# Graph attention, two layers on one core: closing merge restructured, last batch of steps shortened

### What is the reference?

```python
xw = (x @ W).reshape(N, 8, 16)
e = leaky_relu(a_s[src] + a_d[dst], 0.2)          # edges and one self loop for every node
p = exp(e - segment_max(e, dst)[dst])
alpha = p / (segment_sum(p, dst)[dst] + 1e-16)
out = segment_sum(xw[src] * alpha, dst) + bias
x = x + relu(out)
```

### Which lines change?

`merge` for the second layer is replaced by `finish`. The rows `own`, the input `x` and the bias are loaded whole, by three transfers put behind the last load of SyncE's queue in the second edge stage. The factors of all 49 windows are worked out by one sequence of operations; the division goes into the factors. Each of the 7 rounds is then five wide VectorE operations and a store from one of two buffers. In both edge stages, steps past 586 are left out of the last batch, and the loops over batches end one turn earlier, with more batches written out after them (VectorE's were all written out before).

```diff
-BATCHES = -(-(GROUPS + WINDOWS - 1) // NG)
-TURNS = BATCHES // RING
+STEPS = GROUPS + WINDOWS - 1
+BATCHES = -(-STEPS // NG)
+TURNS = BATCHES // RING - 1
...
+    def holds(self, q):
+
+        return not isinstance(self.no, int) or self.no * NG + q < STEPS
...
 def later(b, q, n, do, *more):
...
-    if at.exists():
+    if at.holds((q + n) % NG):
...
-                    for q in range(NG):
+                    for q in filter(b.holds, range(NG)):
...
             run(sp, load)
+            if not edge:
+                sp.dma_start(t.own1[:, :, :], lay.table.rearrange("(w p) d -> p w d", p=P)).then_inc(t.last_in, 16)
+                sp.dma_start(t.x1[:, :].rearrange("p (w d) -> p w d", d=D), lay.x_in.rearrange("(w p) d -> p w d", p=P)).then_inc(t.last_in, 16)
+                sp.dma_start(t.bias1[:, :], bc(io.bias1, P, D)).then_inc(t.last_in, 16)
...
-                    if cc:
+                    if cc and cc.holds(q):
                         sums(cc, q)
...
-                for q in range(NG):
+                for q in filter(b.holds, range(NG)):
                     need = needed(b.no * NG + q)
...
-                if cc:
+                if cc and cc.holds(q):
                     add_sums(cc, q)
...
                 if c and q == 4:
-                    weigh_rows(c, 1)
+                    if c.holds(1):
+                        weigh_rows(c, 1)
                     rescale(c)
...
-                    if edge and b.exists():
+                    if edge and b.holds(q):
                         weigh(b, q)
...
-                    if edge and b.exists():
+                    if edge and b.holds(q):
                         reduce(b, q)
...
+def finish(nc, kit, io, t, lay):
...
+            for r in range(CHUNKS):
+                sp.wait_ge(made, r + 1)
+                at, full = r * CH * P, CH if r < CHUNKS - 1 else CH - 1
+                sp.dma_start(io.out[at:at + full * P, :].rearrange("(w p) d -> p w d", p=P), res[r % 2][:, 0:full, :]).then_inc(stored[r % 2], 16)
...
+            act.activation(fac[:, :, :, :], down[:, :, :, :], ACT.Exp).then_inc(grown, 1)
...
+            def factors():
+                dve.wait_ge(t.last_in, 16 * 3)
+                step(dve.tensor_tensor(raw[:, :, :], own[:, :, :, C], a_dst, ALU.add))
+                step(dve.scalar_tensor_tensor(sl[:, :, :], raw[:, :, :], SLOPE, raw[:, :, :], ALU.mult, ALU.max), False)
...
+                step(dve.tensor_tensor(den[:, :, :], sums[:, :, :, C], fac[:, 0], ALU.mult))
+                step(dve.tensor_tensor(den[:, :, :], den[:, :, :], fac[:, 1], ALU.add))
+                step(dve.tensor_scalar(den[:, :, :], den[:, :, :], 1e-16, None, ALU.add))
+                step(dve.reciprocal(den[:, :, :], den[:, :, :]))
+                step(dve.tensor_tensor(fac[:, :, :, :], fac[:, :, :, :], bc(den[:, :, :].unsqueeze(1), P, 2, WINDOWS, H), ALU.mult))
...
+            def scale(r):
+                a, b = sums[:, chunk(r), :, 0:C], own[:, chunk(r), :, 0:C]
+                dve.tensor_tensor(a, a, wide(0, r), ALU.mult).then_inc(scaled, 1)
+                dve.tensor_tensor(b, b, wide(1, r), ALU.mult).then_inc(looped, 1)
...
+            factors()
+            scale(0)
+            for r in range(CHUNKS):
+                join(r)
+                if r + 1 < CHUNKS:
+                    scale(r + 1)
+                add_bias(r)
+                add_input(r)
...
-        merge(nc, kit, io, t, l1)
+        finish(nc, kit, io, t, l1)
```

More of the change, by code:

```diff
@@ L527, in exists, with missing, ends_at @@
         return not isinstance(self.no, int) or self.no < BATCHES
+    def holds(self, q):
+        return not isinstance(self.no, int) or self.no * NG + q < STEPS
+    def missing(self):
+        return max((self.no + 1) * NG - STEPS, 0) if isinstance(self.no, int) else 0
+    def ends_at(self):
+        return (self.no + 1) * NG - self.missing() if self.missing() else (self.no + 1) * NG
 def behind(b, n):
@@ L838, in turn_scores @@
             def turn_scores(c):
-                pe.wait_ge(scored, (c.no + 1) * (NG if edge else 1))
+                pe.wait_ge(scored, c.ends_at() if edge else c.no + 1)
                 if c.some_before:
@@ L864, in sums @@
                     if edge:
-                        pe.wait_ge(vals_in[c.slot], (c.turn + 1) * NG * 16)
+                        pe.wait_ge(vals_in[c.slot], ((c.turn + 1) * NG - c.missing()) * 16)
                     pe.wait_ge(tops_kept, c.no + 1)
@@ L971, in scores_gat @@
                     dve.wait_ge(scored, b.no)
-                dve.wait_ge(msg_made, (b.no + 1) * NG)
+                dve.wait_ge(msg_made, b.ends_at())
                 dve.tensor_reduce(raw[:, :, :], msg[b.slot][:, 0:3 * HG].rearrange("p (g k h) -> p g h k", k=3, h=H), AX,
                                   ALU.add).then_inc(msg_added, 1)
-                for q in range(NG):
+                for q in filter(b.holds, range(NG)):
                     need = needed(b.no * NG + q)
@@ L984, in scores_gat @@
                     dve.wait_ge(dif_made, b.no - RING + 1)
-                dve.wait_ge(joined, (b.no + 1) * NG)
+                dve.wait_ge(joined, b.ends_at())
                 dve.scalar_tensor_tensor(score[b.slot][:, :, :].rearrange("p h g -> p g h"), raw[:, :, :], SLOPE, raw[:, :, :], ALU.mult, ALU.max).then_inc(scored, 1)
@@ L1116, in before_reduce @@
                 if c and q == 4:
-                    weigh_rows(c, 1)
+                    if c.holds(1):
+                        weigh_rows(c, 1)
                     rescale(c)
             def after_reduce(c, cc, q):
-                if cc and q < 2:
+                if cc and q < 2 and cc.holds(q + 3):
                     weigh_rows(cc, q + 3)
@@ L1124, in after_reduce @@
                     weigh_rows(c, 0)
-                if c and q == 4:
+                if c and q == 4 and c.holds(2):
                     weigh_rows(c, 2)
@@ L1579, in _ @@
                     stage_rows(i)
[L1582 to L1587, removed]
+def finish(nc, kit, io, t, lay):
+    H, C, R, RW, VW = lay.H, lay.C, lay.R, lay.RW, lay.VW
     with ExitStack() as ctx:
         def sb(name, shape):
-            return kit.sb(n + name, shape, F32, ctx)
+            return kit.sb("f_" + name, shape, F32, ctx)
         def sem(name):
[L1593 to L1628, removed]
@@ new lines, in sem @@
+            return kit.sem("f_" + name)
+        raw, sl, seen, old, new, den = (sb(k, [P, WINDOWS, H]) for k in ("raw", "sl", "seen", "old", "new", "den"))
+        down, fac = sb("down", [P, 2, WINDOWS, H]), sb("fac", [P, 2, WINDOWS, H])
+        res = [sb(f"res{i}", [P, CH, D]) for i in range(2)]
+        acc = t.acc[:, :].rearrange("p (w v) -> p w v", v=VW)
+        sums = acc[:, :, 0:RW].rearrange("p w (h r) -> p w h r", r=R)
+        own = t.own1[:, :, :].rearrange("p w (h r) -> p w h r", r=R)
@@ L1629, in merge, with chunk @@
+        a_dst = lay.dst_table[:, :].rearrange("p (w h) -> p w h", h=H)
+        vec, grown = sem("vec"), sem("grown")
+        scaled, looped, joined, biased = sem("scaled"), sem("looped"), sem("joined"), sem("biased")
+        made, stored = sem("made"), [sem("stored_even"), sem("stored_odd")]
+        SCORE, DOWN, ALPHA = 2, 7, 12
         block = ctx.enter_context(nc.Block())
+        def chunk(r):
+            return slice(r * CH, (r + 1) * CH)
         @block.sync
         def _(sp):
-            sp.dma_start(bias[:, :], bc(lay.bias_out, P, D)).then_inc(loaded, 16)
@@ L1674, in _ @@
+            sp.dma_start(io.out[NODES - LASTW:NODES, :], res[(CHUNKS - 1) % 2][0:LASTW, CH - 1, :]).then_inc(stored[(CHUNKS - 1) % 2], 16)
+            for e in range(2):
+                sp.wait_ge(stored[e], 16 * ((CHUNKS + 1 - e) // 2 + (1 if (CHUNKS - 1) % 2 == e else 0)))
         @block.scalar
         def _(act):
[L1676 to L1715, removed]
-                chunk(0, True)
-                chunk(1)
-                add_results(0, True)
-                with pe.Fori(2, CHUNKS) as r:
-                    chunk(r)
-                    add_results(r - 1)
-                add_results(CHUNKS - 1)
@@ L1725, in _ @@
+            act.wait_ge(vec, DOWN)
+            act.activation(fac[:, :, :, :], down[:, :, :, :], ACT.Exp).then_inc(grown, 1)
         @block.vector
         def _(dve):
-            dve.wait_ge(loaded, 16)
-            if edge:
-                dve.memset(meanT[DE:DE + 1, :], 1.0).then_inc(ones_made, 1)
-            def sums_of(r):
-                return t.acc[:, bass.ds(r * CH * VW, CH * VW)].rearrange("p (w v) -> p w v", v=VW)
-            def mean_attributes(r):
-                a = sums_of(r)
-                dve.tensor_scalar(count[:, :, :], a[:, :, ATTR + DE:ATTR + DE + 1], 1.0, None, ALU.max).then_inc(means, 1)
-                dve.wait_ge(means, 3 * r + 1)
-                dve.reciprocal(count[:, :, :], count[:, :, :]).then_inc(means, 1)
-                dve.wait_ge(means, 3 * r + 2)
```

(107 more changed lines are left out.)

### Where does the old version spend its time?

One profiled execution on the slowest core, in us unless ns is written; L12 is line 12 of the kernel. 1 busy time (PEld: TensorE's weight loads), 2 busy tenths in 40 slices (PEclk: granted clock), 3 DMA queues, 4 the chain that ended last, 5 costly groups with the idle time before them and its releaser, 6 DMA issues. The chain is left out here.

```text
span 4456.8 us, 103736 instructions
## 1 busy us (share of the span) xinstructions
PE 3347.1 (75%) x22476; PEld 2904.4 (65%) x22477; DVE 3212.1 (72%) x9861; ACT 2645.2 (59%) x7864; POOL 3133.2 (70%) x3294
## 2 busy tenths in 40 slices
PE   6899999999999999999646666666666666666661
PEld 4788888888888888888635555555555555555551
DVE  4888888888888888888855565555556555555557
ACT  3666666666666666666267666666666666666650
POOL 1777777777777777777417777777777777777771
PEclk8999999999999999999767877777778777777875
DMA  3544444444444444444322222222222222222223
GB/s 94 119 114 111 114 113 114 113 115 113 114 113 110 115 114 113 112 115 111 78 72 60 60 59 60 59 60 59 60 59 60 59 59 60 59 60 59 60 58 89
DMA packets 456705, 384.06 MB, mean 86 GB/s; under 512 B 308419, under 2 KB 401318, under 8 KB 456458
## 3 DMA queue, kind: packets, MB, share of 16 engines
q0 software_dynamic: 106256, 232.59, 23.5%
q1 hardware_dynamic: 349482, 146.10, 13.1%
q10 hardware_dynamic: 720, 3.21, 0.2%
HBM read 367.45 MB, written 14.15 MB: 86 GB/s over the span
## 5 line engine op out<-in xcount | busy, mean ns | idle before, releaser
L670 POOL DMA_INDIRECT gat_rows<-table,src_k x1614 | 1534.3, 951 | 491.9 <-issue 462.4
L670 POOL DMA_INDIRECT gatv_rows<-table,src_k x1614 | 1531.5, 949 | 493.4 <-issue 469.0
L831 PE MATMUL gatv_msg<-we,gatv_attrT 128*128 128x132 f32 x3540 | 721.2, 286 | 19.8 <-issue 6.5
L873 PE MATMUL gatv_agg<-gatv_val,gatv_hot 128*128 128x201 f32 x3540 | 709.8, 336 | 23.9 <-DVE acc L1091 19.6
L873 PE MATMUL gat_agg<-gat_val,gat_hot 128*128 128x144 f32 x3540 | 696.2, 346 | 1.2 <-DVE acc L1091 1.2
L833 PE MATMUL gatv_msg<-xr,gatv_hotT 128*128 x3540 | 695.0, 278 | 0.0
L873 PEld LDWEIGHTS gat_agg<-gat_val,gat_hot 128*128 128x128 f32 x3540 | 628.0, 246 | 5.1 <-issue 1.8
L758 ACT ACTIVATE gat_hotT<-gat_hotT_ps 128x384 bf16<-128x384 f32 x590 | 283.6, 481 | 565.2 <-PE gat_hotT_ps L808 564.2
L740 ACT ACTIVATE gat_hot<-iota,gat_place 128x128 f32<-128x128 f32 x1770 | 577.5, 390 | 68.6 <-PE gat_agg L873 57.6
L873 PEld LDWEIGHTS gatv_agg<-gatv_val,gatv_hot 128*128 128x128 f32 x3540 | 586.8, 192 | 34.0 <-issue 32.9
L831 PEld LDWEIGHTS gatv_msg<-we,gatv_attrT 128*128 128x128 f32 x3540 | 539.9, 192 | 80.7 <-issue 77.3
(11 more groups left out here) (269 smaller groups left out, 5777.5 us busy)
## 6 DMA issues: line engine op xcount, KB each, us to landing
gatv_attrT<-in_attrT SPq DMA_DIRECT2D x590, 96.0 KB
gatv_val<-in_attr SPq DMA_DIRECT2D x590, 96.0 KB
gatv_rows<-table,src_k POOLq DMA_INDIRECT x1614
gat_rows<-table,src_k POOLq DMA_INDIRECT x1614
gat_res<-resets_r SPq DMA_DIRECT2D x118, 60.5 KB
gatv_res<-resets_r SPq DMA_DIRECT2D x118, 30.2 KB
gatm_own<-table POOLq DMA_DIRECT2D x7, 476.0 KB, 4.3
m_own<-table SPq DMA_DIRECT2D x7, 462.0 KB, 7.0
```

The source lines that it names most:

```text
L670: pool.indirect_dma_start(rows[:, at:at + RW], None, lay.table, bass.IndirectOffsetOnAxis(t.src_k[:, group * GS + j:group * GS + j + 1], 0 ...
L831: pe.matmul(out, attrT[q][:, j * P:(j + 1) * P], t.we[:, :, :].rearrange("k h r -> k (h r)"), start=True, stop=False)
L873: ins = pe.matmul(agg[q % 2][:, 0:VW], hot[c.slot][:, s, :], val[c.slot][:, s, :], start=j == 0, stop=j == GS - 1)
```

### What were the times without the change?

| what | value |
|---|---|
| median of 3 runs | 4446.71 us (4443.95 to 4448.38) |
| profiled execution, own time | 4458.45 us |
| span of the profiled execution | 4456.8 us |
| PE busy | 3347.1 us (75%) |
| DVE (VectorE) busy | 3212.1 us (72%) |
| POOL (GpSimd) busy | 3133.2 us (70%) |
| ACT (ScalarE) busy | 2645.2 us (59%) |
| HBM read, written | 367.45 MB, 14.15 MB |

### Faster or slower?

Faster: a run takes 0.95% less time than it did.

The changed kernel takes 4404.22 us (median of 4 runs, 4403.0 to 4406.46) against 4446.95 us before: 42.7 us less, a ratio of 0.9905 with a 95% interval of 0.9888 to 0.9923. Its profiled execution took 4404.08 us, with a span of 4402.0 us.

The account below looks back on a forecast made before the run. VectorE was taken to set the end in the closing merge, and the gathers to pace the edge stage. Merge 28 us plus missing steps 16 made 44, less 2 to 3 for the loads: 4405 us expected, 4392 to 4419.

Parts of the forecast that it names:

- The merge: Closing merge after the last sum: 78.4 us before, 50.5 with the rounds after, 28 us less.
- the wait for the first loads: Start of the closing merge: VectorE's 7.2 us of waiting should vanish, as the loads come during the edge stage.
- the repeated small operations: Closing merge: small operations, paid once instead of every round, take 11 us in all.
- 39 us on the rounds: Closing merge's seven rounds: wide operations fall from six to five, 35 x 1.09 = 38.2 us, about 39 with gaps.
- VectorE hardly pauses in the old rounds: Closing merge before the change: seven rounds of 10.2 us in which VectorE hardly pauses.
- The missing steps: Last batch of each layer: four empty steps lost, about 8 us in each layer, 16 together.
- the drain follows directly: End of each edge stage: the pacing gathers have ended, so dropping empty steps shortens the pipeline's drain directly.
- The rival that the written-out batches did it: Experiment's rival, drain of both layers: written-out batches shorten it, up to 17 us faster, 4430 us; no chance given.
- the gathers end at 4341.5 us: Second edge stage before the change: the gathers, which pace it, have ended by 4341.5 us.
- The early loads: End of the second edge stage: new loads running beside the last gathers cost 2 to 3 us.
- The way to a slower time: Last gathers: loads and gathers slow each other to half speed, gathers end 25 us later, about 4460 us; slower 0.03.
- near 30 us for the 6.6 MB: Early loads: at the middle's rate (7 x 462 KB issued together, 7.0 us each to land) 6.6 MB need near 30 us.

### Why was the prediction right, and which term was off?

The prediction was 4405 us, 42 below before; 4404.2 us was measured, 42.7 below. The main cause is the closing merge, 78.4 us from the last sum to the last result before and 47.5 us after; the missing steps give about 16 us more, and the early loads take 7 back. Timed apart, the two halves of the change add up: the new merge with its early loads, all steps kept, took 4421.7 us, 24.9 us less than the kernel before, and the missing steps with the old merge 4429.0 us, 17.6 less; together 42.5 us.

- **The merge: 28 us forecast, 30.9 in the traces.** It was right that VectorE sets the end there, and that the wait for the first loads (7.2 us), one wide operation of six in each of seven rounds (7.6 us) and the repeated small operations would go. With the loads moved alone, and the rounds left as they were, the kernel took 4445.0 us against 4446.6: no difference. So the gain stands on the operations: that merge took 71.3 us, and the new one 47.5. How the 23.8 us between them divide was read from the traces, not run apart: the small operations with the pauses around them, 71.3 less 46.3 us of wide ones = 25.0 us over seven rounds, became 11.2 us (4349.7 to 4360.9), as forecast (11); the wide ones went from 46.3 to 36.4 us. Of these 9.9 us, 7.7 are the operation that is gone and 0.5 the first one of a round, which has 896 elements instead of 952. The forecast had put 39 us on the rounds, 1.09 us on every wide operation and a little for gaps; with the next round's scaling between, independent operations start 1.00 us apart, a round is 5.13 us, and this is nearly all of the 2.9 us by which the merge was better than forecast. The forecast also said that VectorE hardly pauses in the old rounds. It paused for 9.25 of the 71.3 us with the loads moved alone, and for 1.98 of 47.5 in the new merge; as the forecast took whole stretches and not busy time, this did not hurt its sum.
- **The missing steps: 16 us forecast.** Left out alone, with the old merge, they made the kernel 17.6 us faster. From the last gather's issue to the end of the edge stage the traces with 590 steps have 35.9 to 37.4 us in the first layer and 28.6 to 31.4 in the second, those with 586 have 27.6 to 29.0 and 22.3 to 23.2: about 8 and 7 us. That the drain follows directly was right. The rival that the written-out batches did it fell: with the loops cut one turn shorter and all steps kept, the time was 4446.6 us against 4449.0 before, within the measurement. A detail was wrong: the forecast had the gathers end at 4341.5 us in the trace of before, but the last one was only issued at 4342.3 us; it moves no term of the sum.
- **The early loads: 2 to 3 us forecast, 7.4 measured.** This is the step that was mis-sized. The forecast took the gathers to lose little beside the loads. In fact 6.6 MB queued as one block raised the DMA share from 0.25 to 0.93 over 33 us, and the gathers, whose issue paces the stage, paused 7.4 us longer in that time. Two of the three long pauses, 4.0 of the 7.4 us, ended 0.8 us after GpSimd had seen the rows of an earlier group land, for which the program makes it wait before it issues more. That the lost time is lost to the end was shown by the loads moved alone, where 7.1 us of pauses ate the 7.1 us that the merge had gained. Spreading the loads over fourteen pieces agrees: the pauses fell to 4.5 us and the time by 3.0, to 4401.3 us, on another occasion. "DMA: Bandwidth & Descriptors" of the Trainium skill (section "Queues, rings and completion order") says that a DMA engine takes turns between its queues, a packet at a time; the trace agrees in that the gathers slowed but went on while the block moved.
- **The way to a slower time**, in which loads and gathers halve each other's speed, did not come: loads and gathers together moved 299 GB/s in the 26 us to 4322 us, the last gather was issued at 4326.5 us, and the own rows were first read at 4350 us. The forecast's near 30 us for the 6.6 MB does not follow from seven loads issued together that land in 7.0 us each; in the trace of before they were issued over 6.6 us and landed within 7.2 us of their issue, so that the 3.2 MB took up to 14 us.

The two errors (3 us too little for the merge, 5 too little for the loads) have opposite signs, so the total fits better than its terms, which is luck. The terms as measured in the traces add to 39 us (30.9 + 15.6 - 7.4); the 4 us to the measured 42.7 lie within the spread of executions (4442 to 4452 us for one kernel, that of before) and are not assigned.

### What carries over to other kernels?

Small operations repeated over blocks at the end of a kernel cost their busy time and the pauses around them on the engine that sets the end: 25 us of 56-element operations and pauses became 11 us once they ran over 392 elements. A transfer moved from a serial tail into a stage paced by another transfer isn't free: read the pauses of the pacing queue, look for the wait in the program that makes them, and try the transfer in pieces rather than as one block. Steps that do no work cost their length in the drain behind the last gather, where nothing else paces the pipeline any more.

### What was not expected of the hardware?

Two wide VectorE operations with no dependence between them start 1.00 us apart though each is recorded with 1.08 us; with a dependence, and the program's wait for it, the step is 1.12 us. Whether the dependence or the wait makes the difference was not tried. 35 steps of 1.12 us would be 39.2 us, and the rounds took 36.4, so the order was worth some 2.8 us here (an estimate). And a second transfer behind a large one held its issuer: 11.5 us for the issue of the input's load behind the own rows' (0.46 us), and 12.3 us for the 64 KB bias behind that. With the loads in pieces the issues took 0.35 to 0.39 us each, and the bias 0.45 us.
